# Four groups of a gated attention block: a pipelined loop against one interleaved straight order

**Profiler page.** How to read it: one execution, slowest core, us unless ns; L and a number is a source line. 1 busy time by engine, 2 the same in 40 slices (tenths; PEclk the granted TensorE clock), 3 DMA queues, 4 the chain that set the end, 5 groups by cost and what they waited for, 6 DMA issues and landing times.

```text
span 376.5 us, 8009 instructions
## 1 busy us (share of the span) xinstructions
PE 316.2 (84%) x2527; PEld 249.3 (66%) x2532; DVE 245.8 (65%) x718; ACT 233.5 (62%) x777; POOL 172.9 (46%) x287
## 2 busy tenths in 40 slices
PE   2899989889979975789999999999999998618233
PEld 1388648548746734669988989899898977414032
DVE  2674546763785657457677777877776778446966
ACT  1533694683776683387777778777777876307370
POOL 3130304315132321164568686868685858552013
PEclk9999998996999897999999999999999999957955
DMA  7930000000000002000000000000000000000003
GB/s 202 210 92 2 0 22 2 2 21 0 0 0 0 0 0 57 0 1 2 2 3 2 2 3 2 2 3 2 2 3 2 2 1 3 2 0 0 0 0 111
DMA packets 12481, 7.12 MB, mean 19 GB/s; under 512 B 3808, under 2 KB 12000, under 8 KB 12448
## 3 DMA queue, kind: packets, MB, share of 16 engines
q1 hardware_dynamic: 11728, 6.51, 6.8%
q10 hardware_dynamic: 720, 0.20, 0.3%
HBM read 5.66 MB, written 1.05 MB: 18 GB/s over the span
## 4 chain that ended last, share of the span: by engine, by line
PE 61%; DVE 19%; issue 5%; POOL 5%; ACT 5%; DMA 2%; SPq 1%; DVEq 1%; POOLq 0%; ACTq 0%
PE psum L900 12%; PE psum L1008 8%; PE psum L1195 8%; PE psum L1209 7%; PE psum L904 5%; PE psum L906 4%; PE psum L905 4%; PE psum L1038 3%; DVE work L1419 2%; POOL rstd L487 2%; DMA KT<-in_L_xattn_Wkv 2%; DVE st L1410 2%; DVE hgm L1683 2%; PE psum L1102 2%; PE psum L1095 2%
## 5 line engine op out<-in xcount | busy, mean ns | idle before, releaser
L841 ACT ACTIVATE work<-psum,nmx 128x129 f32<-128x129 f32 x256 | 83.3, 419 | 23.9 <-DVE nmx L1566 23.9
L900 PE MATMUL psum<-ident,work 128*128 128x128 f32 (+2 forms) x416 | 68.5, 292 | 16.3 <-DVE work L1419 4.7
L900 PEld LDWEIGHTS psum<-ident,work 128*128 128x128 f32 (+2 forms) x416 | 48.1, 149 | 30.0 <-issue 7.9
L567 POOL TENSOR_TENSOR work<-work,rden 128x512 f32<-128x512 f32 x64 | 66.4, 1038 | 0.0
L1566 DVE TENSOR_REDUCE nmx<-psum 128x4 f32<-128x516 f32 x64 | 41.7, 690 | 28.8 <-PE psum L1008 28.7
L841 ACT ACTIVATION_READ_ACCUMULATOR work<-psum,nmx 128x1 f32 x256 | 58.5, 228 | 0.0
L904 PE MATMUL psum<-split 128*128 128x256 f32 (+2 forms) x128 | 55.2, 431 | 0.1
L1560 DVE COPY work<-psum 128x512 f32<-128x512 f32 x64 | 44.0, 687 | 7.8 <-PE psum L900 4.8
L905 PE MATMUL psum<-split 128*128 128x256 f32 (+2 forms) x128 | 46.1, 361 | 0.0
L906 PE MATMUL psum<-split 128*128 128x256 f32 (+2 forms) x128 | 46.0, 360 | 0.0
L1008 PE MATMUL psum<-KT,work 64*128 64x129 f32 x512 | 37.8, 285 | 1.7 <-DVE den L1576 1.0
(11 more groups left out here) (186 smaller groups left out, 558.0 us busy)
## 6 DMA issues: line engine op xcount, KB each, us to landing
KT<-in_L_xattn_Wkv SPq DMA_DIRECT2D x2, 384.0 KB, 5.8
X<-in_x SPq DMA_DIRECT2D x1, 768.0 KB, 7.1
out_x<-X SPq DMA_DIRECT2D x3, 256.0 KB, 2.3
work<-in_ctx SPq DMA_DIRECT2D x3, 192.0 KB, 2.6
work<-in_L_xattn_Wq SPq DMA_DIRECT2D x1, 512.0 KB, 8.2
KT<-in_L_xattn_Wout SPq DMA_DIRECT2D x1, 512.0 KB, 5.0
work<-in_L_xattn_Wout SPq DMA_DIRECT2D x1, 512.0 KB, 4.2
X<-in_x SPq DMA_DIRECT2D x1, 256.0 KB, 2.8
```

What stands on the lines that cost most here:

```text
L567: pool.tensor_tensor(sx_[:, :, 0:S], sx_[:, :, 0:S], bcast(rden[n % 2][:, :], S), ALU.mult).then_inc(p_ready.sem, 1)
L841: ins = act.activation(Sx[n % 4][:, j, :], psum[:, here, (j // 2) * K1:(j // 2 + 1) * K1], ACT.Exp, bias=nmx[n % 2][:, j:j + 1], accum_out ...
L900: return pe.transpose(dst, src, ident[0:m, 0:m])
```

**Old kernel.**

| what | value |
|---|---|
| median of three runs | 375.56 us |
| profiled execution, its own time | 378.98 us |
| span of the profiled execution | 376.5 us |
| TensorE busy | 316.2 us (84%) |
| VectorE busy | 245.8 us (65%) |
| ScalarE busy | 233.5 us (62%) |
| GpSimd busy | 172.9 us (46%) |
| chain that ended last | TensorE 61%, VectorE 19%, issue 5%, GpSimd 5%, ScalarE 5% |

**Task.**

```python
x = x + tanh(g_xattn[0]) * cosine_attention(layernorm(x), ctx)       # cosine of two 64-wide projections
x = x + tanh(g_ffn[0])   * ternary_ffn(layernorm(x))                 # rows quantised to int8, inner width 512
x = x + tanh(g_xattn[1]) * attention(layernorm(x), ctx)              # 16 heads of 64, a null key, softmax
x = x + tanh(g_ffn[1])   * int8_ffn(layernorm(x))                    # inner width 352, one scale for the tensor
```

**Patch.** The loop and its prologue and epilogue are replaced by one written-out order on each engine. The attention and feed-forward of all four groups are interleaved, and the 64 key and value units are numbered through and stand between the other steps. The high and low halves of the context exist twice. The first norm, the quantised rows and the third norm get tiles of their own, in parts of V that are written last. Twenty uses of PSUM bank 3 follow one another in a fixed list. The load of Wq moves from the start to the time when group 3's context is read, into the room of the context tiles, and the second load of Wout moves with it. The clock-keeping matmuls go, and so do the register-addressed waits. The diff, cut:

```diff
-        split = Region("split", 4 * INNER + 2 * T, F32R)
+        split = Region("split", 4 * INNER + 4 * T, F32R)
...
-        ca_hi, ca_lo = split.carve(T), split.carve(T)
...
+        ca_hi, ca_lo = ([split.carve(T, 4 * INNER + T * (2 * n + k)) for n in range(2)] for k in range(2))
...
-        wq_f = work.carve(INNER, 7700)
+        wq_f = work.carve(INNER, FREE_EARLY)
...
+        xn1 = spare(B - 1)
+        u = [spare(B - 2)] * (NG - 1) + [v_sb.rearrange("p (b d) -> p b d", b=G)]
+        xn3 = [spare(B - 3)] * (NG - 1) + [t_sb.rearrange("p (b d) -> p b d", b=G)]
...
+        third_in, third_out = sig("third_in"), sig("third_out")
+        THIRD = (("cm", 0), ("xn", 0), ("v", 0), ("cm", 1), ("xn", 1), ("v", 1), ("xn", 2), ("u", 0), ("v", 2),
+                 ("xn", 3), ("cm", 2), ("u", 1), ("v", 3), ("u", 2), ("cm", 3), ("xn3", 0), ("u", 3),
+                 ("xn3", 1), ("xn3", 2), ("xn3", 3))
...
-        def run_a(eng, step):
-
-
-            step(0, None)
-            with eng.Fori(1, NG) as i:
-                step(i, i - 1)
-            step(None, NG - 1)
...
-            load(wq_f, wq, ld_wq)
...
+            sp.wait_ge(norm2_done.sem, norm2_done.at(2, NG - 1))
+            load(wq_f, wq, ld_wq)
+            sp.wait_ge(cos_step.sem, cos_step.at(0, NG))
+            sp.wait_ge(third_in.sem, third_in.at(third(("u", NG - 1)) + 1))
             load(wo, wo_v, ld_wo2)
...
+            def kv(k):
+
+                i, j = divmod(k, NKV)
+                if k >= 2:
+                    pe.wait_ge(kv_out.sem, kv_out.at(k - 1))
...
+            def third_free(use):
+                if third(use) == 0:
+                    pe.wait_ge(setup_a.sem, setup_a.at(1))
+                else:
+                    pe.wait_ge(third_out.sem, third_out.at(third(use)))
...
-            def keep_clock(dst, n):
-
-
-                for _ in range(n):
-                    pe.matmul(dst[:, 0:I1], wgT1[:, 0:P], wuT1[:, 0:I1], start=True, stop=True)
...
+            for k in range(37, 43):
+                kv(k)
+            h_transposes(2, 0)
+            kv(43)
+            h_transposes(2, 1)
+            h_transposes(2, 2)
+            down(2, 0)
+            kv(44)
+            u_transposes(3)
+            h_transposes(2, 3)
+            down(2, 1)
+            kv(45)
+            down(2, 2)
+            next_transposes(1)
+            down(2, 3)
+            gate_up(3, 0)
+            for k in range(46, 48):
+                kv(k)
+            gate_up(3, 1)
+            kv(48)
+            gate_up(3, 2)
+            for k in range(49, 51):
+                kv(k)
+            gate_up(3, 3)
+            for k in range(51, 54):
+                kv(k)
+            next_transposes(2)
+            for k in range(54, 57):
+                kv(k)
+            h_transposes(3, 0)
+            h_transposes(3, 1)
+            kv(57)
+            h_transposes(3, 2)
+            down(3, 0)
+            h_transposes(3, 3)
+            down(3, 1)
+            kv(58)
+            down(3, 2)
+            kv(59)
+            down(3, 3)
+            for k in range(60, 64):
+                kv(k)
+            q_first(0, bank[0])
+            q_first(1, bank[1])
+            next_transposes(3)
+            q_first(2, bank[0])
+            q_first(3, bank[1])
+            scores(0)
...
```

More of the change, by code:

```diff
@@ L173, in flamingo_kernel @@
         assert work.at <= 7700
-        wo = work.carve(NCH * D, 7700).rearrange("p (c d) -> p c d", c=NCH)
+        wo = work.carve(NCH * D).rearrange("p (c d) -> p c d", c=NCH)
         kat = [0]
@@ L435, in _ @@
             load(X[:, G:B, :], x_v[:, G:B, :], ld_x)
[L437 to L445, removed]
+            for s in range(1, NG):
+                sp.wait_ge(ctx_tr.sem, ctx_tr.at(1, s - 1))
+                sp.wait_ge(cm_done.sem, cm_done.at(1, s - 1))
+                sp.dma_start(ctx_g, ctx_v[:, s * G:(s + 1) * G, :]).then_inc(ctx_loaded.sem, 16)
+            sp.wait_ge(ctx_tr.sem, ctx_tr.at(1, NG - 1))
+            sp.wait_ge(third_in.sem, third_in.at(third(("cm", NG - 1)) + 1))
+            sp.wait_ge(norm2_done.sem, norm2_done.at(2, NG - 1))
+            load(wq_f, wq, ld_wq)
+            sp.wait_ge(cos_step.sem, cos_step.at(0, NG))
+            sp.wait_ge(third_in.sem, third_in.at(third(("u", NG - 1)) + 1))
             load(wo, wo_v, ld_wo2)
@@ L511, in fill_null_keys @@
                                  ones_of).then_inc(null_keys.sem, 1)
[L513 to L552, removed]
@@ new lines, in first_rstd, with norm_power @@
+            def first_rstd(s):
+                pool.wait_ge(stats1.sem, stats1.at(2 * G, s))
+                rsqrt(mv1[:, :, 1], ve1[:, :], rstd1[:, :], 1.0, LN_EPS, ve1_done, rstd1_done, s)
+            def norm_power(s, k):
+                pool.wait_ge(norm2_out.sem, norm2_out.at(k + 1, s))
+                if s > 0 and k == 0:
+                    pool.wait_ge(bc_done.sem, bc_done.at(1, s - 1))
+                if s > 0 and k == 1:
+                    pool.wait_ge(cos_step.sem, cos_step.at(1, s - 1))
+                pool.tensor_tensor(rn[:, k, :], n2[:, k, :], half[:, 0:G], ALU.pow).then_inc(rnorm.sem, 1)
@@ new lines, in _ @@
+            masked_context(0)
+            first_rstd(0)
+            masked_context(1)
+            prepare_weights()
+            norm_power(0, 0)
+            first_rstd(1)
+            norm_power(0, 1)
+            first_rstd(2)
+            masked_context(2)
+            second_rstd(0)
+            first_rstd(3)
+            norm_power(1, 0)
+            norm_power(1, 1)
+            second_rstd(1)
+            norm_power(2, 0)
+            h_scaled(0, 0)
+            h_scaled(0, 1)
+            norm_power(2, 1)
@@ new lines, in _ @@
+            h_scaled(0, 2)
+            h_scaled(0, 3)
+            masked_context(3)
+            second_rstd(2)
+            norm_power(3, 0)
+            norm_power(3, 1)
+            h_scaled(1, 0)
+            h_scaled(1, 1)
+            h_scaled(1, 2)
+            h_scaled(1, 3)
+            third_rstd(0)
+            second_rstd(3)
+            h_scaled(2, 0)
+            h_scaled(2, 1)
+            h_scaled(2, 2)
+            h_scaled(2, 3)
+            third_rstd(1)
+            split_x(0)
@@ new lines, in xn_evac, with text_evac @@
+            def xn_evac(s):
+                act.wait_ge(third_in.sem, third_in.at(third(("xn", s)) + 1))
+                act.activation(xnT, bank[3], ACT.Copy).then_inc(third_out.sem, 1)
+            def text_evac(s):
+                act.wait_ge(tT_done.sem, tT_done.at(1, s))
+                if s == 0:
+                    act.wait_ge(ld_bias.sem, ld_bias.at(32))
+                else:
+                    act.wait_ge(dots_done.sem, dots_done.at(1, s - 1))
+                act.activation(t_sb[0:H0, :], bank[0][0:H0, :], ACT.Identity,
+                               bias=bcol[:, 1:2]).then_inc(t_ready.sem, 1)
@@ new lines, in _ @@
+            ctx_evac(0)
+            split_wkv(0)
+            context_high(0)
+            text_evac(0)
+            text_squares(0)
+            split_wkv(1)
+            kv_evac(0)
+            xn_evac(0)
+            kv_evac(1)
+            gate_functions()
+            image_evac(0)
+            for k in range(2, 4):
+                kv_evac(k)
+            image_squares(0)
+            ternary_out()
+            act.wait_ge(setup_a.sem, setup_a.at(3))
+            act.activation(table_out[:, :], tg[:, 0:1], ACT.Silu)
@@ new lines, in _ @@
+            for k in range(4, 7):
+                kv_evac(k)
+            context_high(1)
+            for k in range(7, 9):
+                kv_evac(k)
+            int8_out()
+            kv_evac(9)
+            xn_evac(1)
+            kv_evac(10)
+            ctx_evac(1)
+            text_evac(1)
+            kv_evac(11)
+            text_squares(1)
+            image_evac(1)
+            kv_evac(12)
+            image_squares(1)
+            kv_evac(13)
+            xn_evac(2)
+            kv_evac(14)
@@ new lines, in _ @@
+            u_evac(0)
+            kv_evac(15)
+            silu(0, 0)
+            ctx_evac(2)
+            kv_evac(16)
+            silu(0, 1)
+            image_evac(2)
+            text_evac(2)
+            silu(0, 2)
+            text_squares(2)
+            silu(0, 3)
+            for k in range(17, 19):
+                kv_evac(k)
+            image_squares(2)
+            kv_evac(19)
+            xn_evac(3)
+            kv_evac(20)
+            context_high(2)
+            kv_evac(21)
+            h_quantised(0, 0)
@@ new lines, in _ @@
+            h_quantised(0, 1)
+            u_evac(1)
+            h_quantised(0, 2)
+            h_quantised(0, 3)
+            ctx_evac(3)
+            image_evac(3)
+            silu(1, 0)
+            text_evac(3)
+            kv_evac(22)
+            text_squares(3)
+            silu(1, 1)
+            silu(1, 2)
+            kv_evac(23)
+            image_squares(3)
+            silu(1, 3)
+            for k in range(24, 29):
+                kv_evac(k)
```

(428 more changed lines are left out.)

689 lines of the change are left out of this document (232 added, 457 removed).

**Predicted.** TensorE was taken to bound the first part: start near 14 us, plus 102 for groups, 11 set-up and first queries, 11 half pace, 6 waits, ending near 144 us. With the attention unchanged, 359 us was predicted, range 347 to 371.

**Outcome.** The kernel now needs 8.9% less time.

The changed kernel took 0.911 of the time of before, with a 95% interval of 0.901 to 0.922: about 33 us less, twice the 16.6 us that were forecast, and below the range. Measured again beside the experiments, unedited, the ratio was 0.919 (0.913 to 0.925), the median 343.8 us.

The account below looks back on a forecast made before the run.

Parts of the forecast that it names:

- the 16.6 us that were forecast: The first part, from the loads to the attention's first exponents, ends near 144 us instead of 160.6, 16 to 17 us earlier.
- TensorE carries the first part: From the loads to the attention's first exponents, TensorE sets the time, busy 28.64 of 32 us in one loop turn.
- its waits and the clock lost behind them would be filled: In the interleaved groups, key and value units fill TensorE's waits, also in the last group's chain, which took 15.4 us.
- the attention would not change: Behind the first part, the attention was to stay unchanged, with the gain of 16 to 17 us in the first part.
- The fear that the attention would start at half clock: Without clock-keeping matmuls the attention starts at half clock; with misplaced waits and bank 3's strict order, about 377 us results.
- The sum: For the first part: TensorE's start near 14 us plus 102, 11 and 11 us gives 138; 6 more gives 144 us.
- Work: TensorE in the first part: 102 us for four groups at 25.5 each, and 11 for weight set-up and first queries.
- The half pace at the start: Early TensorE matmuls run at half pace, 0.43 us at 18.12 us; an estimated 11 us, expected to remain.
- Waits: In the first part, 6 us added to the sum for waits in the fixed order and the tail.

**Why the prediction had the right cause and half the size.**

**What the gain is.** The first part, all the work that stands ahead of the second attention's rounds, ended at 123.4 instead of 160.6 us, and what follows took as long as before. The main cause is that key and value units (three matmuls each, 64 in all), which depend on nothing in a group's chain, now stand in TensorE's queue wherever that chain makes it wait: behind the first key unit TensorE was idle for 15.4 us before and is idle for 1.4 us now. With most of the fillers of only the last chain moved ahead of it the kernel took 357.0 us instead of 343.8, and with those of only one middle chain moved 355.5. So either place is worth 12 to 13 us, more than a third of the gain. Writing the loop out without a new order gave 5 us (368.9 against 373.9), and loading the value half of Wkv later again cost 2.5 to 5 us. These are sizes of single edits and need not add up.

By an estimate from the two traces, the 37.2 us of the first part are about 16 us of idle time, about 7 us because the half pace at the start ended 14 us earlier, another 7 to 10 us of half pace in five later stretches that the kernel before had (20.5 us together) and the changed kernel has not, and a rest of 4 to 7 us, mainly work that fell away, as the clock-keeping matmuls. That the earlier end of the half pace at the start comes from the new order is not shown.

**The mechanism as forecast.** The prediction said that TensorE carries the first part, that its waits and the clock lost behind them would be filled, also in the last group's chain, and that the attention would not change. That held: TensorE's idle time in the first part fell from 24.4 to 8.3 us, the mean granted clock of the stretch rose from 0.94 to 1.00, and everything behind the first part took 217.5 us against 215.9. The fear that the attention would start at half clock without the clock-keeping matmuls did not come true: TensorE is busy 10.56 of the last 11.4 us of the first part at a granted clock of 1.00.

**The sum, and the step that failed.** The first part was to end at 144 us and ended at 123.4. The step that failed is the sum: from the first key unit at 13.4 us on, 130 us were forecast and 110 measured, and three of its terms were too large.

- Work. 25.5 us for each of four groups and 11 us for weight set-up and first queries were added, 113 us. What is left of the measured 110 us without 4.4 us for the half pace and 1.4 us of idle time is 104 us, so this term was about 9 us too large. Added up by line from the trace, with time at half pace counted half, set-up and first queries took about 7.3 us instead of 11; about 3.0 us of group 0's work was done before 13.4 us, where the sum began; and a group took about 24.9 us instead of 25.5.

- The half pace at the start. 11 us were added for it, as before the change. In the changed kernel it ended near 22 us, so from 13.4 us on it cost half of 8.8 us, 4.4 us: about 6.6 us too much.

- Waits. 6 us were added for the fixed order and the tail. After the first key unit TensorE idled 1.4 us in the whole first part: about 4.5 us too much.

**What the sum could not see.** The 25.5 us were TensorE's busy time times its granted clock in one loop turn of the kernel before (80 to 112 us), 28.64 x 0.89, and busy time holds waits. In the kernel before, a unit that waits for its bank shows no idle time:

```profile
101.73 0.40 PE L906 MATMUL psum<-split 96*128 96x512 f32 x1
102.14 0.50 PE L904 MATMUL psum<-split 96*128 96x512 f32 x1
```

The starts are 0.41 us apart where 0.23 is the full pace, and the printed end of the first reaches to the second's start, so 0.18 us of waiting counts as busy. The Trainium skill, page "Perfetto Trace Analysis", section "Identifying the Most-Contended Engine", says that matmul busy share is no good measure of how close a kernel is to its limit, because matmuls are pipelined; the two rows agree. They explain little of the miss, though: the kernel before has 8 such waits between units behind its early half pace, 1.4 us in all, and the changed kernel still has 5, 0.8 us in all. The price of a unit, too, was read a little high, 0.78 us from a pair whose first stood behind other matmuls: right behind one another, units of the changed kernel start 0.69 us apart (101.28 and 101.97 us).

**Why the fillers are worth more than the idle time they fill.** The waits in the two bare chains cost twice. With the last chain bare, TensorE was idle 5.6 us between 110 and 120 us, and in the next 10 us its granted clock was 0.63 on the mean, with the same matmul every 0.43 instead of 0.23 us. With a middle chain bare, 7.2 us of idle time were followed by 6 us at 0.51. The level after the waits is 1.2 GHz of 2.4. The Trainium skill, page "TensorE: Matmul & The Clock Gate", section "Part 1: The HAM clock gate (the "warmup" mystery)", says that the clock is throttled by default and that activity releases it; the fall behind both gaps agrees. That the gaps are the cause is argued from the order in time; the clock also fell in places where TensorE showed no gap.

**What stays open.** TensorE left the half pace of the start at about 22 us in the changed kernel, at 27 with Wkv loaded as before, at 28 in the old order with the loop written out, at 33 (and for 3 us before) with the key half awaited alone in that order, and at 36 in the kernel before. Why was not tried by itself, so the 5 us of the written-out loop are not split into the loop's own cost and an earlier full pace. The doubled context tiles and the list of bank 3 were not undone alone.

**What to carry to other kernels.**

Work that depends on nothing near it belongs in an in-order queue at the places where a chain of other engines makes that queue wait, and some of it should be kept back for the last chain: here 11 or 18 of 64 such units, moved out of one chain, cost 12 to 13 us each time. Take the round allowances of a sum from rows like its main terms: the group's work was read within 0.6 us, and most of the miss lies in allowances of 11, 11 and 6 us for set-up, half pace and waits that measured about 7, 4 and 1. Read waits from start to start, since a busy sum hides some of them. And price a gap on TensorE with the slower pace behind it, not only with its own length.

**What the runs showed of the hardware.**

At the start the granted clock reads 1.00 while the pace is half. In the changed kernel's window from 10 to 20 us it is 1.00, and the matmuls of a key unit follow one another at 0.43 us, not at 0.23:

```profile
10.00:20.00 10.00, 8.57 (x27) 6.48 (x27) 6.84 (x18) 4.24 (x8) 0.00 (x0) 1.00 0.77 194
```

So before the first change of the clock that a trace records, the pace of equal matmuls has to be read, not the column. How long this lasted also differed, to about 22 us here and to about 36 us in the kernel before, where TensorE was busy for all of the 16 us before that.

A wait is not the only thing that the clock falls behind. In the execution with the last chain bare, TensorE was busy for all of 52 to 59 us at a granted clock of 1.00, long before the moved units, and from 59.0 to 62.5 us the clock was at half. In the one with a middle chain bare the same came at 59.7 us. The changed kernel, with the same order of work up to there, kept full clock in the execution shown above.
